# Bias halves and routing tables moved from the start of the graph stage to its end

## The diff under test

ACT, in place of POOL, makes the high halves: those of b1 at the end of its step 32 (UNITS is 32), those of b2 behind its wide tables, ahead of the wait for the slots. DVE makes b1's low half at the end of its step 33 and b2's low half ahead of the tile loop. POOL makes its constant tables in steps 32 to 35, not in steps 3 to 6. TensorE waits for b2 at the first use of it in the tile loop.

```diff
-        CONSTS, SEEDS = 14, 3
+        CONSTS, SEEDS = 14, UNITS
...
-            def high_biases():
-                pool.wait_ge(small_ld, 16 * SMALL)
-                pool.wait_ge(lean_ok, LEAN)
-                pool.wait_ge(y_ok, 3)
-                pool.tensor_scalar(b1_hl[0:E, :], b1_in[0:E, :], WSCALE, None, ALU.mult).then_inc(b1_ok, 1)
-                pool.wait_ge(b1_ok, 1)
-                pool.tensor_scalar(b1_hl[32:32 + E, :], b1_in[32:32 + E, :], WSCALE, None, ALU.mult).then_inc(b1_ok, 1)
-                pool.wait_ge(b1_ok, 2)
-                pool.tensor_scalar(b2_h[32:33], b2_in[32:33], WSCALE, None, ALU.mult).then_inc(b2_ok, 1)
-                pool.wait_ge(b2_ok, 1)
-                pool.tensor_scalar(wts[0:1, :, B2:WPE], b2_in[0:1], WSCALE, None, ALU.mult).then_inc(b2_ok, 1)
-                pool.wait_ge(b2_ok, 2)
-
             def step(t):
...
-                if isinstance(t.i, int) and t.unit(0)[0] == 2:
-                    high_biases()
                 if isinstance(t.i, int) and SEEDS <= t.unit(0)[0] < SEEDS + 4:
                     tables(t.unit(0)[0])
...
+            def high_biases(high, given, made):
+                act.wait_ge(small_ld, 16 * SMALL)
+                act.wait_ge(lean_ok, LEAN)
+                act.activation(high, given, ACT.Copy, scale=WSCALE).then_inc(made, 1)
...
                 if isinstance(t.i, int) and t.unit(0)[0] == 2:
                     small_weights()
+                if isinstance(t.i, int) and t.unit(0)[0] == UNITS:
+                    high_biases(b1_hl[0:E, :], b1_in[0:E, :], b1_ok)
+                    high_biases(b1_hl[32:32 + E, :], b1_in[32:32 + E, :], b1_ok)
                 if isinstance(t.i, int) and t.unit(0)[0] >= W_STEP - 1:
                     halves(t.unit(0)[0] - W_STEP)
...
+            high_biases(b2_h[32:33], b2_in[32:33], b2_ok)
+            high_biases(wts[0:1, :, B2:WPE], b2_in[0:1], b2_ok)
             act.wait_ge(slot_ok, 1)
...
-            pe.wait_ge(b2_ok, 3)
             pe.wait_ge(table_ok, 1)
...
+                    if v == 0:
+                        pe.wait_ge(b2_ok, 3)
...
-                if isinstance(t.i, int) and t.unit(0)[0] == 4:
-                    low_biases()
+                if isinstance(t.i, int) and t.unit(0)[0] == UNITS + 1:
+                    low_b1()
...
-            def low_biases():
-                dve.wait_ge(b2_ok, 2)
+            def low_b1():
                 dve.wait_ge(b1_ok, 2)
                 dve.scalar_tensor_tensor(b1_hl[32:32 + E, :], b1_in[32:32 + E, :], WSCALE, b1_hl[32:32 + E, :], ALU.mult,
                                          ALU.subtract).then_inc(b1_ok, 1)
+
+            def low_b2():
+                dve.wait_ge(b2_ok, 2)
                 dve.scalar_tensor_tensor(wts[32:33, :, B2:WPE], b2_in[32:33], WSCALE, b2_h[32:33], ALU.mult,
                                          ALU.subtract).then_inc(b2_ok, 1)
...
             normal_x(3)
+            low_b2()
             for u in range(TILES):
```

## What the kernel has to compute

```python
def reference(x, adj, W, b, Wr, br, ln_g, ln_b, W1, b1, W2, b2):
    # graph stage: 128 graphs of 128 nodes, 128 features
    degree = jnp.sum(adj, axis=-1)
    d = jnp.where(jnp.isinf(degree ** -0.5), 0.0, degree ** -0.5)
    norm_adj = adj * d[:, :, None] * d[:, None, :]
    x = x + relu(norm_adj @ (layernorm(x) @ W.T + b))
    # expert stage: 8 experts, the best two of each token, hidden width 512
    xt = layernorm(x)                      # 16384 tokens
    probs = softmax(xt @ Wr + br)
    top_p, top_idx = top_k(probs, 2)
    weights = top_p / top_p.sum(-1, keepdims=True)
    xe = layernorm(xt)[None] * ln_g[:, None] + ln_b[:, None]
    h = gelu(einsum('end,edh->enh', xe, W1) + b1[:, None])
    y = einsum('enh,ehd->end', h, W2) + b2[:, None]
    return x + (weights[..., None] * y_of_top_idx).sum(1)
```

## The kernel as it stood

| | before |
|---|---|
| median of 3 runs | 685.44 us (685.24 to 685.61) |
| the profiled execution's own time, and its span | 685.41 us, 683.7 us |
| busy share PE / DVE / ACT / POOL | 88 / 83 / 75 / 74% |
| cadence of the graph stage, 39 to 160 us | 4.69 us a unit |
| POOL's four bias steps | 14.77 to 23.54 us |
| chain of the last end: PE / DVE / ACT / POOL | 72 / 12 / 6 / 3% |

### Its profile

How to read it: one execution, slowest core, us unless ns; L and a number is a source line. 1 busy time by engine, 2 the same in 40 slices (tenths; PEclk the granted TensorE clock), 3 DMA queues, 4 the chain that set the end, 5 groups by cost and what they waited for, 6 DMA issues and landing times.

```text
span 683.7 us, 23992 instructions
## 1 busy us (share of the span) xinstructions
PE 603.4 (88%) x8611; PEld 565.7 (83%) x8611; DVE 570.6 (83%) x1925; ACT 510.6 (75%) x952; POOL 505.2 (74%) x509
## 2 busy tenths in 40 slices
PE   3688878778775569999999999999999999999994
PEld 2577778777214469999999999999999999999994
DVE  6699998887999958888888888888888888888874
ACT  3988888888748647777777777777777777777772
POOL 8999989888759454677767776777767767776773
PEclk9999999999755579999999999999999999999998
DMA  6255555577039111111111111111111111111110
GB/s 192 71 157 177 158 180 183 154 229 230 5 8 15 3 33 34 43 46 51 48 44 47 50 49 43 49 46 50 46 46 51 46 44 48 50 46 42 50 54 29
DMA packets 54428, 50.35 MB, mean 74 GB/s; under 512 B 23010, under 2 KB 39538, under 8 KB 54324
## 3 DMA queue, kind: packets, MB, share of 16 engines
q1 hardware_dynamic: 44624, 29.76, 19.9%
q0 software_dynamic: 9056, 19.04, 10.1%
q10 hardware_dynamic: 644, 0.12, 0.1%
HBM read 31.73 MB, written 17.17 MB: 72 GB/s over the span
## 4 chain that ended last, share of the span: by engine, by line
PE 72%; DVE 12%; ACT 6%; issue 5%; POOL 3%; DMA 1%; ACTq 0%; POOLq 0%; DVEq 0%
PE banks L1029 59%; ACT xd L775 6%; PE banks L914 5%; PE banks L922 4%; PE banks L1036 3%; PE banks L930 2%; DVE lo_hot L1289 1%; DVE lo_hot L1295 1%; POOL y L577 1%; DVE wts L1161 1%; DMA gnn_b_col<-in_gnn_b 1%; DVE hi_ge L1291 1%; DVE r_slot L1271 1%; DMA tile_row<-token_rows,list_i 0%; DVE stats L1115 0%
## 5 line engine op out<-in xcount | busy, mean ns | idle before, releaser
L1434 DVE TENSOR_TENSOR hid_l<-banks,hid_h 128x1024 f16<-128x1024 f32 (+1 forms) x155 | 178.4, 1151 | 63.8 <-ACT banks L872 63.6
L870 ACT ACTIVATE hid_h<-banks 128x1024 f16<-128x1024 f32 (+1 forms) x155 | 149.8, 966 | 99.0 <-PE banks L1029 99.0
L1029 PE MATMUL banks<-xh,wts 128*128 128x128 f16 x2312 | 221.1, 220 | 1.9 <-DVE xl L1352 1.9
L1029 PE MATMUL banks<-wts,hid_h 128*128 x2312 | 220.7, 219 | 0.0
L1029 PE MATMUL banks<-wts,hid_l 128*128 (+1 forms) x1156 | 209.4, 219 | 0.1
L1029 PE MATMUL banks<-xl,wts 128*128 128x128 f16 x1156 | 203.4, 220 | 0.0
L701 POOL DMA_INDIRECT tile_row<-token_rows,rest_i x149 | 154.4, 1036 | 49.5 <-issue 40.0
L1029 PEld LDWEIGHTS banks<-xh,wts 128*128 x2312 | 184.3, 98 | 3.3 <-DVE xl L1352 2.6
L1029 PEld LDWEIGHTS banks<-wts,hid_h 128*128 128x128 f16 x2312 | 177.8, 98 | 3.0
L707 POOL DMA_INDIRECT out<-result,rest_i x122 | 123.8, 1014 | 71.9 <-DVE result L1396 52.6
L872 ACT ACTIVATE banks<-banks 128x1024 f32<-128x1024 f32 (+1 forms) x155 | 147.3, 950 | 4.9
(11 more groups left out here) (265 smaller groups left out, 994.8 us busy)
## 6 DMA issues: line engine op xcount, KB each, us to landing
x_in<-in_x SPq DMA_DIRECT2D x32, 256.0 KB, 2.7
adj_in<-in_adj SPq DMA_DIRECT2D x32, 256.0 KB, 3.1
token_rows<-x SPq DMA_DIRECT2D x32, 256.0 KB, 3.8
tile_row<-token_rows,rest_i POOLq DMA_INDIRECT x149
w_f<-in_w SPq DMA_DIRECT2D x2, 1024.0 KB, 8.5
out<-result,rest_i POOLq DMA_INDIRECT x122, 2.3
token_rows<-scales SPq DMA_DIRECT2D x1, 384.0 KB, 28.5
tile_row<-token_rows,list_i POOLq DMA_INDIRECT x6
```

Of the source, the lines that this page charges most:

```text
L870: act.activation(hid_h[:, u % 3, 0:k], z, ACT.Gelu, scale=1.0 / WSCALE).then_inc(hh_ok, 1)
L1029: last = pe.matmul(out, stationary, moving, start=start, stop=stop)
L1434: dve.tensor_tensor(hid_l[:, u % 3, 0:k], z_u, hid_h[:, u % 3, 0:k], ALU.subtract).then_inc(hl_ok, 1)
```

## Forecast, written ahead of the run

It took an ACT-PE loop of 4.69 us a unit to bound the graph stage, then DVE up to the token rounds. Sum: 685.4 - 1.3 (start) + 5.1 (end) = 689.2 us, range 686.6 to 691.2 us.

## On the chip

Run time stayed within half a per cent, up by 0.41%.

The changed kernel takes 688.22 us (median of 6 runs, 687.92 to 688.94) against 685.59 us of the kernel before in the same comparison: ratio 1.0041, interval 1.0028 to 1.0053. It is slower by 2.63 us. The profiled execution took 688.2 us, its span is 686.5 us.

A forecast was written before the change was run, and what follows sets the result against it.

The forecast's parts named there:

- The wait at the end: End of graph stage: DVE's b1 low half waits for two ACT activations; logits start at 170.3 us, a loss of 5.1 us.
- no slack lies behind: After the graph stage's end: DVE has no slack behind the 5.1 us loss, the chain lying on DVE to the token rounds.
- The gain at the start: Start: POOL's bias steps leave, but ACT has a backlog; of nearly 9 us about 1 on the path, taken as 1.3 us.
- strongest way to the other side: Start: whole POOL stall of 8.8 us is on the path, ACT's backlog melting; 681.7 us; faster by over 0.2% given 0.08.
- the forecast's upper value of 2.5 us: Start: gain up to 2.5 us if matmuls after ACT's coefficient wait (2.07 us in place of 1.16) also recover.
- The tables and b2 at the end: End: last POOL tables, some 1.7 us, fit 1.78 us of POOL idle; b2 halves fall into ACT and DVE idle time.

## Looking back

### Why the prediction was right

The forecast was 689.2 us, slower, with 686.6 to 691.2 us as its range; 688.22 us were measured. The main cause of the slowdown is a wait that the change gave DVE at the end of the graph stage: it makes b1's low half at the end of its step 33, for which it needs two activations that ACT makes at the end of its step 32, and DVE comes there almost a step ahead of ACT. DVE stood for 5.84 us, and the logits behind it came 9.05 us after the last xd (ACT's scaling of the last unit's features, the end of the ACT-PE loop) in place of 3.81 us.

**The wait at the end: right, also in size.** Forecast was a loss of 5.1 us, from where both engines stood in the timeline before; the traces show 5.24 us. The greater part is the wait without any work: with nothing but such a wait added to the kernel before (on ACT's copy of the transpose ahead of the activations) it took 689.06 us in place of 685.51 us, and the logits came 3.37 us later. The other 1.87 us agree with the work that stands behind that copy, the two activations of 1.26 us and the low half of 0.68 us. And with the changed kernel's low half moved two steps later, the activations and tables left in place, the loss ahead of the logits was nil and the time 684.92 us. That no slack lies behind was right as well: the difference of 3.00 us at the logits is 2.94 us at the one-hot of the pairs, 27 us later, and 2.66 us at the first tile. What gave back that last 0.3 us was not tried.

**The gain at the start: right in kind, wrong in size.** The forecast was that of nearly 9 us of bias steps on POOL only 1.3 us were on the path, ACT having a backlog of work. The backlog is there, and the "strongest way to the other side", by which all 8.8 us come back, fell. But the gain was 2.24 us. That is under the forecast's upper value of 2.5 us, which the two figures given for it (a wait of 0.93 us, matmuls 0.91 us slower) do not add up to. The mis-sized step is to count the one wait of 0.93 us that the timeline showed and to take the slow matmuls behind it as a separate matter that might or might not recover. Behind both stand arrears that the bias steps left and that reach ACT through DVE's coefficients. At the wait of 0.93 us they are DVE's as well as POOL's: the chain of waits of the kernel before runs from POOL's bias steps and its next power through DVE's two low halves to the coefficients (start us, us, engine, tile, line):

```profile
23.61 1.67 POOL y L577
...
26.90 0.80 DVE b_hl L1167
27.70 1.23 DVE wts L1169
...
32.61 0.09 DVE nms L1154
```

Behind it, with the tables still in these steps, they are POOL's. A step costs POOL 2.92 us for the powers and 1.27 us for the sum, 4.19 us of the 4.69 us cadence, so it works off arrears by only 0.5 us a step, and with its tables it was busy for 12.00 of the 12 us from 36 to 48 us. After the change it is 9.61 us. In the kernel before, the slow matmuls covered waits for late coefficients, which come back where the matmuls are fast.

The kernel before with that one wait added at its end shows this, as its program at the start is the same. The granted clock there was lowered from 24 to 30 us and not from 34 to 38 us. Times by stretch of the kernel before, then of that one (window, length, busy us of PE, PEld, DVE, ACT and POOL, granted clock, DMA share, GB/s):

```profile
24.00:30.00 6.00, 3.37 (x25) 2.98 (x26) 4.57 (x12) 5.97 (x19) 5.92 (x8) 1.00 0.39 125
...
34.00:38.00 4.00, 3.58 (x17) 3.58 (x18) 3.47 (x20) 2.46 (x7) 4.00 (x6) 0.57 0.35 110
```

```profile
24.00:30.00 6.00, 4.31 (x23) 4.06 (x24) 4.48 (x11) 5.78 (x17) 5.92 (x8) 0.72 0.39 121
...
34.00:38.00 4.00, 3.49 (x31) 3.49 (x32) 3.48 (x19) 3.04 (x9) 4.00 (x5) 1.00 0.40 131
```

Its waits on ACT from 12 to 156 us have this row (what waited, on what, us in total, times, longest):

```profile
ACT xd L775 <- DVE nms L1154: 1.9, 4, 0.7
```

And DVE in turn waited there for POOL's power (timeline):

```profile
36.49 1.23 DVE L1139 SCALAR_TENSOR_TENSOR mr<-mv,y 128x4 f32<-128x4 f32 x1 [0.48 <-POOL y L577]
```

The slow matmuls came earlier there, ACT waited for coefficients four times and not once, and the last xd began at 161.43 us in both. (Counted from ACT's first work the loop was 0.55 us shorter there; two profiles of the same start differ by this much.) Where b2's two steps had left POOL, the loop from ACT's first work to the last xd took 147.0 to 147.5 us in five kernels, whatever was done with b1 and the tables; in the three that kept them it took 149.0 to 150.0 us. Nor is this the clock's doing: of the five, three (the changed kernel among them) ran at a granted clock of 0.50 for a part of 26 to 31 us, and two at the full clock from 24 to 42 us. So the gain goes with b2's halves: 5.5 us on POOL and, as it moved with them each time, the low half of 1.2 us on DVE. What each of the two is worth alone was not tried. With b2's halves alone moved, the kernel took 682.81 us, 2.6 us less than before. Moving the tables alone made the loop 0.94 us shorter, which, from one profile each, suggests that they are part of the arrears while b2 is there. POOL had caught up in that kernel and waited 2.30 us for DVE; what was left of the loss was a wait of 1.07 us for coefficients and slow matmuls behind it (ACT waited 1.46 us for them in place of 0.56 us).

**The tables and b2 at the end: right for this kernel, by luck.** The forecast weighed only the last tables, taken as 1.7 us, against the 1.78 us that POOL idles before its last power. They took 1.4 us and fit. Those of step 33, 1.9 us, were not weighed. They cost nothing here as DVE's wait left POOL idle for 4.14 us behind them; with the tables at the start again the changed kernel took 688.64 us. Without that wait they cost about 1 us: with b1 back at the start DVE took 28.24 us from the logits to the one-hot, and 27.35 us with the tables back as well. b2's high halves (201.23 to 203.37 us on ACT) lie ahead of a wait of 7.47 us, and its low half (1.22 us on DVE) ahead of one of 2.98 us, as forecast.

### What to carry to other kernels

Before work is put at the end of an engine's step, look up when each engine reaches that step: here a handover one step apart in the program was a wait of 5.84 us, and two steps later there was no wait. Work at the start costs what the engine that carries it cannot catch up: an engine that is busy for 4.19 of 4.69 us a step pays for a stop over several steps, and the trace may show its lateness under another name. When a piece moves costlessly into a hole, ask what made the hole, since its price returns when the hole is closed.

### What was not expected of the hardware

A small DVE operation that starts while POOL's sum (128x512 f32) runs can last until that sum ends. Over all eight profiles, from 20 to 180 us, this held for each of the 248 COPY, TENSOR_SCALAR and SCALAR_TENSOR_TENSOR operations that started inside one: none ended before it. In the kernel with b1 back at the start DVE's copy of 128x8 took 1.24 us and ended at 168.04 us, POOL's sum at 168.01 us; with the tables back at the start it took 0.16 us, and the addition ahead of it, 0.53 us, ended at 166.85 us with POOL's sum at 166.81 us. DVE's statistics were not held: those that start at 60.23 us in the changed kernel, inside a sum from 60.21 to 61.48 us, took their usual 0.84 us. The Trainium skill (GPSIMD Engine Reference, Specifications) says that POOL's interfaces to the on-chip memory SBUF are shared with DVE, with contention from DVE instructions in a 2-port mode or with two inputs in SBUF. The pairs above agree that some operations are held and others not, and no run here shows which mode they used.

TensorE's granted clock was 0.57 of full in the mean from 34 to 38 us in the profile before (0.50, the level of 1.2 GHz, from 35 to 37 us), after PE had idled for 2.89 us up to 25.84 us and for 1.89 us up to 34.42 us. In the kernel with one wait added far behind it was 0.72 from 24 to 30 us, after an idle time of 2.87 us up to 25.69 us, and full from 30 to 38 us, though both run the same program up to there. In the kernel with the low half two steps later it stayed full from 24 to 42 us, though PE had idled for 2.89 us up to 26.04 us. The Trainium skill (TensorE: Matmul & The Clock Gate, What's actually happening) says that the same kernel has a different number of slow matmuls from run to run. The two profiles of the same start show their place change, and hardly their number (16 and 17 matmuls at the lower level).
